# A decoder layer on eight cores: operands made full height, side taps shared with GpSimd, and the calls of every engine laid out anew

**Profiler page.** The page is one execution under the profiler, slowest core; times in us unless marked ns, Lnnn a source line. Parts: engine busy times, 40 slices in busy tenths (PEclk is TensorE's granted clock), DMA queues, the critical chain, the costliest instruction groups (busy, mean ns, idle before and its releaser), DMA issues.

```text
span 221.0 us, 3978 instructions; the slowest of 8 cores (217.8 to 221.0 us)
## 1 busy us (share of the span) xinstructions
PE 185.1 (84%) x1530; PEld 120.8 (55%) x1530; DVE 147.6 (67%) x312; ACT 151.3 (68%) x215; POOL 55.5 (25%) x85
## 2 busy tenths in 40 slices
PE   0259298999999999999999889999959998469960
PEld 0237173475757486647554557784647997344420
DVE  0385868715721479286866857569799989993971
ACT  2463839851789275797896989958888584375652
POOL 0103296987460000001212110021300001703342
PEclk9999759999999999999999999999999999959995
DMA  5999952250504000057640000000000000000022
GB/s 114 276 338 271 307 182 90 102 190 3 193 9 184 0 0 3 0 186 221 218 141 0 4 0 3 4 0 3 0 0 0 3 1 0 0 3 0 0 95 95
DMA packets 9026, 17.89 MB, mean 81 GB/s; under 512 B 1064, under 2 KB 2600, under 8 KB 8496
## 3 DMA queue, kind: packets, MB, share of 16 engines
q1 hardware_dynamic: 9008, 17.65, 25.2%
HBM read 16.60 MB, written 1.05 MB: 80 GB/s over the span
## 4 chain that ended last, share of the span: by engine, by line
PE 73%; DVE 13%; ACT 6%; DMA 4%; issue 2%; SPq 1%; POOL 0%; DVEq 0%; POOLq 0%; ACTq 0%
PE ps_y L1442 5%; PE ps_f L1643 5%; DVE work L1133 4%; PE ps_o L1584 4%; DMA work<-in_xn 4%; PE ps_y L1541 3%; PE ps_x L1643 3%; PE ps_f L1669 3%; PE ps_x L1669 3%; PE ps_o L1424 2%; PE ps_x L1611 2%; PE ps_f L1463 2%; PE ps_z L1424 2%; PE ps_f L1611 2%; PE ps_f L1372 2%; PE ps_x L1372 2%
## 5 line engine op out<-in xcount | busy, mean ns | idle before, releaser
L441 POOL TENSOR_TENSOR parts<-oT,parts 128x256 f16<-128x256 f32 x8 | 6.1, 763 | 73.7 <-ACT parts L525 73.7
L1070 DVE TENSOR_REDUCE nmax<-ps_x 128x2 f32<-128x512 f32 (+1 forms) x24 | 15.9, 683 | 5.5 <-PE ps_x L1517 5.1
L395 POOL TENSOR_TENSOR sm<-sm,halves 128x1 f32<-128x1 f32 (+1 forms) x14 | 9.7, 696 | 32.7 <-DVE sm L948 23.2
L449 POOL TENSOR_TENSOR work<-work,on 128x1024 f32<-128x1024 f32 x3 | 8.1, 2707 | 38.7 <-ACT on L525 38.7
L1643 PE MATMUL ps_f<-ctxb,w 128*128 128x256 f16 x128 | 15.2, 273 | 2.9 <-DVE work L1133 2.9
L541 ACT ACTIVATE q8a<-rawb,wsc 128x2048 int8<-128x2048 f32 x8 | 15.7, 1990 | 0.2 <-DVE wsc L932 0.2
L1133 DVE SCALAR_TENSOR_TENSOR work<-ps_f,taps,work 128x255 f32<-128x255 f32 x32 | 13.8, 476 | 2.1 <-ACT work L700 1.8
L535 ACT ACTIVATE junk8a<-rawb 128x2048 int8<-128x2048 f32 x8 | 15.2, 1901 | 0.0
L1643 PEld LDWEIGHTS ps_f<-ctxb,w 128*128 128x128 fp8e4 x128 | 12.2, 98 | 5.3 <-DVE work L1133 3.4
L921 DVE TENSOR_SCALAR w<-q8a 128x2048 fp8e4<-128x2048 int8 x8 | 9.7, 1216 | 4.6 <-ACT q8a L541 4.5
L1442 PE MATMUL ps_y<-parts,wv 128*128 128x256 f16 x96 | 11.9, 273 | 0.0
(11 more groups left out here) (265 smaller groups left out, 498.5 us busy)
## 6 DMA issues: line engine op xcount, KB each, us to landing
rawb<-in_w1T SPq DMA_DIRECT2D x4, 1024.0 KB, 5.6
rawb<-in_w2T SPq DMA_DIRECT2D x4, 1024.0 KB, 6.9
xin<-in_x SPq DMA_DIRECT2D x2, 512.0 KB, 6.3
work<-in_xn SPq DMA_DIRECT2D x2, 512.0 KB, 8.1
rawb<-in_WkT SPq DMA_DIRECT2D x1, 1024.0 KB, 10.5
ctxb<-in_ctxT SPq DMA_DIRECT2D x2, 512.0 KB, 13.3
rawb<-in_WvT SPq DMA_DIRECT2D x1, 1024.0 KB, 11.3
rawb<-in_WqT SPq DMA_DIRECT2D x1, 1024.0 KB, 15.1
```

The source lines that it names most:

```text
L395: return tt(dst, src, halves[:, e * TT:e * TT + src.shape[1]], ALU.pow)
L1070: dve.tensor_reduce(dst, ps_x[:, (3 * u + s) % 2].rearrange("p (g k) -> p g k", g=heads), AX.X, ALU.max).then_inc(d_mx, 1)
```

**Starting point.**

| item | value |
|---|---|
| device time, median of 3 runs | 222.53 us (222.51 to 223.54) |
| profiled execution, its own time | 222.79 us |
| its span, slowest core (the page) | 221.0 us |
| spans of the 8 cores | 217.8 to 221.0 us |
| PE busy | 185.1 us |
| DVE busy | 147.6 us |
| ACT busy | 151.3 us |
| POOL busy | 55.5 us |

**Reference program.**

```
x = LN(x + trajectory(x, G))        # diffs, similarity to 256 guides, softmax, window of 8
x = LN(x + attention(x, ctx))       # 16 heads of 32, causal, q/k/v/p projections with biases
# feed-forward, D 512, hidden 2048
h = bit_linear(x, w1)               # 8-bit activations (scale 127/max|row|), ternary weights
h = silu(depthwise_conv1d(h))       # along the sequence:
                                    # y[s] = w0*h[s-1] + w1*h[s] + w2*h[s+1] + b, per hidden channel
x = LN(x + bit_linear(h, w2))       # h scaled to 8 bits by 127/max|h| of its row
```

**Patch.** There are four edits.

- The bias operands grow from 8 to 128 rows, and those of `less` from 16 to 72, filled with zeros.
- For 4 of the 16 tile pairs ScalarE also writes the two side products, and GpSimd adds them.
- VectorE multiplies all eight groups by their scale and does the whole last norm; ScalarE's and GpSimd's shares of it go.
- The lists of calls of all engines, and the order of the loads, are laid out anew.

```diff
-        selc = sb("selc", [16, 8], BF16)
-        bpart = sb("bpart", [8, D], F16)
-        bsel = sb("bsel", [8, 4], F16)
-        nm2 = sb("nm2", [P, 2, 16], BF16)
-        nmr = sb("nmr", [16, 2, P], BF16)
+MROWS = 72
+        selc = sb("selc", [MROWS, 8], BF16)
+        bpart = sb("bpart", [P, D], F16)
+        bsel = sb("bsel", [P, 4], F16)
+        nm2 = sb("nm2", [P, 2, MROWS], BF16)
+        nmr = sb("nmr", [MROWS, 2, P], BF16)
...
-                mm(ps_k[t], bsel[:, 1:2].to_broadcast([8, P]), bpart[:], start=True, stop=False)
+                mm(ps_k[t], bsel[:, 1:2].to_broadcast([P, P]), bpart[:], start=True, stop=False)
...
-                    mm(dst, selc[:, row:row + 1].to_broadcast([16, P]), nmr[:, u % 2], start=start, stop=False,
+                    mm(dst, selc[:, row:row + 1].to_broadcast([MROWS, P]), nmr[:, u % 2], start=start, stop=False,
...
+        ON_POOL = [[4, 6], [2, 5]]
...
+            def up_sides(c, j):
+
+                pool.wait_ge(c_u[c], j + 1)
+                v = h[c][:, 2 * j:2 * j + 2]
+                tt(v[:, :, 1:S], v[:, :, 1:S], sides[c][j][:, :, 0, 1:S], ALU.add).then_inc(c_r[c], 1)
+                pool.wait_ge(c_r[c], 2 * on_pool(c, j) - 1)
+                tt(v[:, :, 0:S - 1], v[:, :, 0:S - 1], sides[c][j][:, :, 1, 0:S - 1], ALU.add).then_inc(c_r[c], 1)
...
+                    if j in ON_POOL[c]:
+                        copy(sides[c][j][:, i, 0, 1:S], bank[:, i * S:i * S + S - 1], taps[:, ht, 0:1])
+                        last = copy(sides[c][j][:, i, 1, 0:S - 1], bank[:, i * S + 1:i * S + S], taps[:, ht, 2:3])
...
-            hid_mult(0, 2)
-            hid_mult(0, 3)
-            hid_mult(1, 3)
+            up_sides(0, 4)
+            up_sides(0, 6)
+            up_sides(1, 2)
+            up_sides(1, 5)
...
+            def last_norm(f, t):
+                dve.wait_ge(f_pow[f], t + 1)
+                ts(x2[:, f, t], x2[:, f, t], mv3[:, f, t, 0:1], sm3[:, f, 1, t:t + 1], ALU.subtract, ALU.mult
+                   ).then_inc(f_out[f], 1)
...
             diag_row(0)
-            hid_maxT(1, 0)
             hid_maxT(1, 1)
+            ffn_down(0, 0)
+            ffn_down(0, 1)
             hid_maxT(1, 2)
             hid_maxT(1, 3)
-            ffn_down(0, 0)
-            ffn_down(0, 1)
             diag_row(1)
```

More of the change, by code:

```diff
@@ L227, in decoder_layer, with on_vector, on_pool @@
         CV = 2 * TT + 4
-        POOL_GROUPS = [NGRP - 2, NGRP - 1]
+        ON_POOL = [[4, 6], [2, 5]]
+        sides = [{4: keys[:, 0, 512:1536], 6: pt0[:, 0:2].rearrange("p a b -> p (a b)")}, {2: keys[:, 1, 0:1024], 5: keys[:, 1, 1024:2048]}]
+        sides = [{j: room.rearrange("p (i k s) -> p i k s", i=2, k=2) for j, room in c.items()} for c in sides]
+        def on_vector(c, j):
+            return sum(1 for i in range(j + 1) if i not in ON_POOL[c])
+        def on_pool(c, j):
+            return sum(1 for i in range(j + 1) if i in ON_POOL[c])
         def wait(eng, s, value):
@@ L367, in _ @@
             load_ctx(0)
+            load_window()
+            stage(1)
             load_taps()
+            stage(3)
             load_masks()
-            stage(1)
+            stage(2)
             load_ctx(1)
-            stage(2)
-            stage(3)
             stage(4)
@@ L465, in all_ones, with all_zeros @@
                 assert prep.k == PG_ONES
+            def all_zeros():
+                prep.link(pool.memset(bpart[:], 0.0))
+                prep.link(pool.memset(nm2[:], 0.0))
+                assert prep.k == PG_ZERO
             def unit_half():
@@ L488, in _ @@
             all_ones()
+            all_zeros()
             lengths(0)
             lengths(1)
+            weights(0)
+            unit_half()
             ctx_low(0)
             split_low(0)
-            weights(0)
+            rstd_traj(0)
             split_low(1)
+            weights(1)
             ctx_low(1)
-            rstd_traj(0)
-            weights(1)
-            unit_half()
+            rstd_traj(1)
             split_low(2)
-            rstd_traj(1)
             split_low(3)
@@ L747, in _ @@
             guide_parts()
+            squares(0)
+            bias_high()
+            traj_tanh(0)
             diff_high(0)
-            squares(0)
-            traj_tanh(0)
             squares(1)
-            bias_high()
+            traj_tanh(1)
             diff_high(1)
-            traj_tanh(1)
             traj_exp(0)
-            ctx_high(0)
             own_high(0)
             weights_high(0)
+            own_high(1)
+            traj_exp(1)
             split_high(0)
+            weights_high(1)
+            ctx_high(0)
             window_high(0)
[L761 to L769, removed]
             proj_high("k", 0, 0)
             proj_high("k", 0, 1)
+            heads_even("k", 0, 0)
+            split_high(1)
+            window_high(1)
+            split_high(2)
+            ctx_high(1)
+            proj_high("k", 1, 0)
+            split_high(3)
+            proj_high("k", 1, 1)
+            traj_norm(0)
+            heads_even("k", 1, 0)
             proj_high("x", 0, 0)
             proj_high("x", 0, 1)
-            heads_even("k", 0, 0)
+            weight_mean(0)
             heads_even("k", 0, 1)
[L776 to L783, removed]
             proj_high("q", 0, 0)
@@ L786, in _ @@
             heads_even("q", 0, 0)
+            traj_norm(1)
+            weight_mean(1)
+            weight_mean(2)
             heads_even("k", 1, 1)
+            heads_even("q", 0, 1)
+            weight_mean(3)
+            att_rowmax(0)
             proj_high("x", 1, 0)
-            heads_even("q", 0, 1)
-            att_rowmax(0)
-            proj_high("x", 1, 1)
             att_exp(0, 0)
@@ L794, in _ @@
             att_exp(0, 2)
+            proj_high("x", 1, 1)
+            att_evict(0)
             att_rowmax(1)
-            att_evict(0)
             att_exp(1, 0)
             att_exp(1, 1)
-            att_exp(1, 2)
             quantise(0)
             quantise(1)
+            att_exp(1, 2)
             quantise(2)
             proj_high("q", 1, 0)
+            proj_high("q", 1, 1)
             att_rowmax(2)
-            proj_high("q", 1, 1)
             att_evict(1)
+            heads_even("q", 1, 0)
             att_exp(2, 0)
+            att_exp(2, 1)
             att_high(0)
[L809 to L812, removed]
+            weight_mean(4)
             att_rowmax(3)
             quantise(3)
-            att_high(1)
+            att_exp(2, 2)
             att_exp(3, 0)
             att_exp(3, 1)
+            att_exp(3, 2)
+            heads_even("q", 1, 1)
+            att_high(1)
             att_evict(2)
-            att_exp(3, 2)
-            weight_mean(4)
             att_evict(3)
+            weight_mean(5)
             att_rowmax(4)
             att_high(2)
-            weight_mean(5)
             att_high(3)
@@ L843, in _ @@
+            att_evict(4)
             x_high(0)
             att_evict(5)
+            att_rowmax(6)
+            x_transposed(0, 0)
+            att_exp(6, 0)
             att_exp(6, 1)
+            att_rowmax(7)
+            x_transposed(0, 1)
             att_exp(6, 2)
[L847 to L851, removed]
             att_exp(7, 0)
             att_exp(7, 1)
+            att_exp(7, 2)
+            att_high(4)
@@ L854, in _ @@
+            att_high(5)
+            quantise(4)
             up_centre(0, 0)
-            att_exp(7, 2)
+            att_evict(6)
+            att_evict(7)
+            quantise(5)
             up_centre(0, 1)
-            att_high(5)
+            up_centre(0, 2)
             att_high(6)
-            att_evict(7)
-            up_centre(0, 2)
             att_high(7)
+            quantise(6)
+            quantise(7)
+            silu(0, 0)
             up_centre(0, 3)
-            quantise(6)
-            silu(0, 0)
@@ L865, in _ @@
-            quantise(7)
-            up_centre(0, 4)
             mid_norm(1, 0)
             mid_norm(1, 1)
+            up_centre(0, 4)
+            x_ints(1)
             up_centre(0, 5)
+            x_high(1)
             silu(0, 1)
+            silu(0, 2)
             up_centre(0, 6)
-            x_ints(1)
-            x_high(1)
-            up_centre(0, 7)
             x_transposed(1, 0)
             x_transposed(1, 1)
-            silu(0, 2)
+            up_centre(0, 7)
             up_centre(1, 0)
+            silu(0, 3)
@@ L879, in _ @@
             up_centre(1, 1)
             up_centre(1, 2)
+            up_centre(1, 3)
+            hid_row(0)
             silu(1, 0)
-            up_centre(1, 3)
-            silu(0, 3)
             up_centre(1, 4)
+            silu(1, 1)
+            hid_wide(0, 0)
             up_centre(1, 5)
             up_centre(1, 6)
-            hid_row(0)
-            silu(1, 1)
+            up_centre(1, 7)
+            hid_wide(0, 1)
             silu(1, 2)
-            up_centre(1, 7)
             silu(1, 3)
-            hid_wide(0, 0)
@@ L893, in _ @@
-            hid_wide(0, 1)
```

(200 more changed lines are left out.)

105 lines of the change are left out of this document (41 added, 64 removed).

**After the run.** Slower: a run takes 32.0% more time than it did.

The changed kernel takes 294.37 us (median of 4 runs, 293.93 to 294.52) against 222.83 us before: a ratio of 1.320, 95% interval 1.316 to 1.324. The forecast was 212 us.

What follows compares the result with a forecast made beforehand. It took TensorE to bound the kernel from about 40 to 160 us and VectorE from 160 to 200 us. It summed 222.5 - 6.5 (tall operands) - 4 (feed-forward part) = 212 us, range 206 to 218.

Steps and rivals of the forecast that it cites:

- the new order of the first 40 us: Start of the kernel, where the lists of calls are laid out anew: counted as no gain, 0 us.
- Tall operands: From about 40 to 160 us: 44 short runs at 0.2 us each cost TensorE 9 us, 6.5 us counted as gained.
- The discount: From 9 us to 6.5 us for short operands, since ScalarE is busy 9 to 9.7 of 10 us in parts.
- Feed-forward part: Moved work on VectorE, GpSimd and ScalarE and TensorE's shorter gap: 4 us counted as gained for all this.
- VectorE's relief: Feed-forward part: VectorE loses 7.6 us of work and takes back at most 4.9 us; net 3 to 4 us.
- a shorter gap ahead of the last down projection: Feed-forward part: TensorE's gap shrinks as it runs that projection's first half earlier; no size of its own, within the 4 us.
- three more multiplications: Feed-forward part: VectorE takes them back at 1.65 us each, at most 4.9 us, less when GpSimd leaves SBUF alone.
- The worst case: From 160 us on: ScalarE becomes the bound, SiLU waits for GpSimd, new lists give back TensorE's saving; 225 us, slower 0.04.
- GpSimd's two additions: Feed-forward part: about 2.7 us for a pair, on an engine that idles there.

**Why the prediction was wrong.**

It said 212 us, faster; the kernel took 294.37 us, slower by 32%.

**The main cause: the new order of calls.** With every edit of the change kept and only the lists of calls and the loads put back as before, the kernel took 217.67 us. So the lists cost 76.7 us. The prediction counted nothing for the new order of the first 40 us, had no term for it behind them, and took over from the kernel before that TensorE is all but never idle from 40 to 160 us. That is the step that failed: in the changed kernel TensorE was busy for 1.08 us from 40 to 50 us and for 1.02 us from 70 to 80 us. The loads' new order is part of the 76.7 us and was not tried alone; no engine of the changed kernel waited longer than 2.5 us for a load.

**How the order costs it.** Each engine takes its calls in the order of its list, and a call that waits holds up everything behind it. ScalarE's copies of the first weight and the first context moved behind an exponential that starts at 36.41 us. GpSimd, idle for 13.14 us, began its part at 41.30 us, where it had begun at 26.15. TensorE's list had this key projection moved ahead of the trajectory matmuls, so TensorE stood still for 13.42 us with those behind it. The result of those matmuls is what GpSimd's next call, the first sequence's standard deviation, then waited 19.89 us for, with the second context behind it; TensorE waited 13.0 us for that context. The engines wait for one another in turns. In a kernel with the new lists up to the first attention scores and the old ones behind them, three calls were moved so that GpSimd works ahead of those waits: it fell from 269.13 to 256.06 us, one execution of each. TensorE's own key projection was not moved in any run, so its share is read from the traces and not shown by an edit. In the attention, two weight conversions ahead of the low halves of the second sequence's x held TensorE for most of a wait of 5.15 us. In a kernel with the old lists up to the first attention scores and the new ones behind them, those two calls were moved: the wait was 2.03 us and the time went from 247.24 us (one execution) to 242.60. The Trainium skill, page "PSUM — Partial Sum Buffer", section "Engine vs sequencer instructions", says that the queues of ScalarE, VectorE and GpSimd are strictly first in, first out, and that matmuls start in program order; these traces agree, by the waits just named.

Split between the stages, the new lists up to the first attention scores cost 51.5 us alone (269.13 against 217.67), and those behind them 29.6 us alone (247.24 against 217.67). Split by what TensorE did, its idle time grew from 215.7 - 178.2 = 37.5 us with the old lists to 292.7 - 195.6 = 97.1 us, 59.6 us more, and its busy time for the same matmuls by 17.4 us. The second part goes with the clock: twelve matmuls of 512 columns took 2.59 us in a stretch without waits and 4.23 us behind 5.15 us of idle time, at a granted clock of 0.61, and the mean granted clock fell from 0.96 to 0.88. From 40 to 50 us, with TensorE nearly idle, it was 0.50, which is 1.2 GHz. The Trainium skill, page "TensorE: Matmul & The Clock Gate", section "What's actually happening", says that the clock is 1.2 GHz by default and that activity brings it to 2.4; the trace agrees, with 0.50 in that stretch and 1.00 from 110 to 120 us, where TensorE was busy throughout. A rival, that taller operands or the moved work pull the clock down, fell: with tall operands alone the mean clock stayed at 0.958, and with all edits in the old order it was 0.946 to 0.962.

Not settled is how the rest of the 76.7 us divides among single calls, and whether the waits that the traces name make up all of it. The two small moves won back 13.1 and 4.6 us; behind the first of them TensorE waited 7.30 us for a VectorE call that the new list also has late.

**Tall operands: right.** The prediction read a price of 0.1 us at each switch between short and tall operands, 9 us for 44 short runs, and counted 6.5 us of it. With this edit alone the kernel took 216.11 us against 222.96, 6.9 us less; four row-maxima matmuls took 0.22 us instead of 0.33, and TensorE's busy time fell by 7.8 us. The discount, made for stretches in which ScalarE is busy too, was near: 6.9 of TensorE's 7.8 us reached the end. What took the rest was not looked for. The Trainium skill, page "TensorEngine Tiling (Array Packing)", section "Key Properties", says that changing the tiling mode drains TensorE. The trace agrees in the effect; that 8 and 16 rows count as another mode than 96 and 128 is an inference, which fits that 72 rows beside 96 and 128 showed no such price.

**Feed-forward part: wrong in size.** The prediction counted 4 us from VectorE's relief and a shorter gap ahead of the last down projection. From the first up projection to the end it was 82.7 us before and 81.8 us after, a gain of 0.9 us. Two terms of opposite sign make it up. From the start of the last up matmul to the end it was 35.6 us before and 31.3 after: the gap did shrink, as forecast, and by the new order, as it was 35.6 us with all edits in the old one. The up projections ahead of it took 47.1 us before and 50.5 after.

The moved work by itself bought nothing: with all edits in the old order the whole part took 84.2 us, against 82.2 us with tall operands alone. VectorE was relieved, from 65.73 to 63.37 us busy in this part, less than the 3 to 4 us counted, and the sum had two terms wrong. It left out the last norm, which brought VectorE four instructions of 0.54 us. It priced three more multiplications at up to 4.9 us by a mean of 1.65 us; in the kernel before, four of VectorE's five took 1.22 us and one, beside a multiplication of GpSimd, 3.37, and all eight in the kernel after took 9.4 us instead of 8.1 for five. With the work moved in the old order, TensorE's matmuls waited 0.8 us for ScalarE's side products (sixteen of about 0.48 us each, ahead of SiLU), a wait that the kernel with tall operands alone has not; what else cost the 2 us is open.

With the new order too, ScalarE becomes the bound. It was busy for 10.00 of 10 us from 230 to 240 us, and the chain of waits in the kernel after runs on it for 32.3 of the 41 us from 222 to 263 us. In the same part of the kernel with the old order (143 to 183 us) that is 3.9 us, and TensorE has 27.1. So the products alone do not make ScalarE the bound; together with the new order they do:

```profile
252.19 0.73 ACT keys L545 x2
252.92 0.46 ACT work L720
253.37 0.73 ACT keys L545 x2
254.10 0.91 ACT work L720 x2
255.28 0.95 ACT work L731
```

L545 into `keys` is the products, L720 the centre taps, L731 SiLU. The worst case named ScalarE as the new bound, and in this part it came true; its 225 us was short by 69 us, since it priced new lists as giving back a gain and not as a loss of their own. It also read ScalarE as busy for 9.2 of 10 us from 160 us on in the kernel before, which holds to 170 us; from 170 to 200 us it was 6.93, 5.98 and 5.17. GpSimd's two additions took 2.5 to 2.8 us a pair, against the 2.7 counted.

**What to carry to other kernels.**

A reordering of in-order lists is an edit of its own, and can outweigh all others: here 76.7 us against 6.9. Before counting on an edit, walk the first few calls that changed place, on all engines at once, with the times of the trace: for each, which semaphore does it wait for, when does that come, and what that is needed elsewhere stands behind it? The numbers for this were in the trace of the kernel before: TensorE's second set of dot products ended at 32.2 us, and the exponential waits for it. GpSimd's low halves of the context and the weight took 3.46 and 4.75 us, so with ScalarE's copies put behind that exponential they could not end ahead of 40.4 us, where the projection that needs them had started at 38.15, and that projection now stood ahead of the trajectory matmuls.

When a list is laid out anew, keep the calls whose input is only a load ahead of those that wait for another engine (moving two such calls of ScalarE forward, and one of GpSimd that waits back, won 13.1 us here), and time the order alone. Pad short contractions to the height of their neighbours when TensorE is the bound: that gave 6.9 us here.

**What the runs showed of the hardware.**

- A run of short operands (8 or 16 rows) between tall ones costs TensorE about 0.1 us on the way in and again on the way out (0.33 against 0.22 us for four matmuls of 128 columns; 2.70 against 2.59 us for the twelve tall ones ahead of a short one). 72 rows cost nothing against 96 and 128. A switch of width shows the same 0.1 us: with tall operands alone, four such matmuls took 0.33 us right behind matmuls whose weights have 32 columns, and a mask matmul of 256 columns 0.22 there instead of 0.11.
- Idle time of TensorE was paid twice here. In the attention stretch with the new lists TensorE was idle for 86.2 - 64.8 = 21.4 us instead of 2.0 with the old ones, and its matmuls took 12.5 us longer (64.76 against 52.26), at a mean granted clock of 0.86 instead of 1.00.
- VectorE's multiplication of 1024 elements took 1.22 us alone and 3.37 us beside one of GpSimd that took 3.39 (both at 202.7 us in the kernel before; GpSimd's other two took 2.36 to 2.37). The mean of 1.65 us for the five comes from that one. In the kernel after, where GpSimd had none to do, all eight took 1.22 us:

```profile
L1159 DVE TENSOR_TENSOR parts<-work,on x5: 1212/1217/3370, 193.3 to 207.1; 128x1024 int8<-128x1024 f32 x5
L449 POOL TENSOR_TENSOR work<-work,on x3: 2362/2372/3386, 187.2 to 202.7; 128x1024 f32<-128x1024 f32 x3
```

The three numbers are the shortest, the median and the longest in ns.
